# Shared borders between the stages of a mamba, mixture and attention kernel: work moved across eight of them

### What is the reference?

```
c = layernorm_gate(x)                      # causal moving averages, gates, gelu, out projection
h = mamba2(layernorm(c))                   # 8 heads of 64, state 64: in-projection, conv of 4, silu, scan,
                                           # y * silu(z), y * rsqrt(mean(y*y)) * norm_w, out-projection
x = x + (c + h) + gelu(layernorm(c + h) @ w1.T + b1) @ w2.T + b2
s = tanh(x @ W1 + b1) @ v                  # pooling: softmax of s over prefix, postfix or all but itself,
p = softmax(mask(s)) @ x / count(mask)     # as the sequence's prompt type says
logits = -|p - keys|**2 + p @ rw.T + rb    # 16 experts, the best 4 of each token, softmax of their logits
x = x + sum_over_best4(w_e * (gelu(p @ w1_e + b1_e) @ w2_e + b2_e))
u = zX * laplacian_x(x) + zY * laplacian_y(x) + zR * x * (1 - x)
a = softmax(q1 k1) - lambda * softmax(q2 k2)        # 4 heads, causal
x = x + (gamma * rmsnorm_per_head(a @ v) * (1 - 0.4707)) @ Wo.T
t = x @ weight[subject].T + bias[subject]
x = x + gate * expert(t)                   # 8 experts, the best 1 of each token, 320 slots each, relu
```

### What was edited?

Eight places are edited, A to H in the order of the program.

A. The first three turns of the output projection move to the end of the state-space layer's TensorE program. The square of the last tile and the root move behind the third copy of the next stage; the sums go straight to `k.rms`. The first lines below end `ssd_phase` on TensorE and on ScalarE, the last stand in `outmlp_phase` on ScalarE behind copy `i`; `AHEAD` is 3.

```diff
+            for i in range(AHEAD):
+                turn_gated(nc, k, i)
...
             square(NT - 2)
-            square(NT - 1)
-
-            nc.scalar.activation(k.rms[:, :], ss[:, :], ACT.Sqrt, bias=k.eps[:, 0:1], scale=0.25 / DI)
...
+                if i == AHEAD - 1:
+                    nc.scalar.activation(sq[:, :, :], k.yg(NT - 1), ACT.Square,
+                                         accum_out=k.rms[:, NT - 1:NT]).then_inc(k.m_ss, 1)
+                    act.wait_ge(k.m_ss, NT)
+                    nc.scalar.activation(k.rms[:, :], k.rms[:, :], ACT.Sqrt, bias=k.eps[:, 0:1],
+                                         scale=0.25 / DI).then_inc(k.o_sd, 1)
```

```diff
-                nc.gpsimd.tensor_tensor(parts[1][:, :], whole, parts[0][:, :], ALU.subtract).then_inc(k.p_w, 1)
+                for at in range(0, FB * E, W):
+                    piece = slice(at, at + W)
+                    last = nc.gpsimd.tensor_tensor(parts[1][:, piece], whole[:, piece], parts[0][:, piece], ALU.subtract)
+                last.then_inc(k.p_w, 1)
...
-            normalize(NW - 1)
+            root(NW - 1)
             for g in range(NW * FB):
+                if g == 2:
+                    normalize(NW - 1)
...
-                    if g == 4:
+                    if g == LATE + 1:
                         normalized(NW - 1)
...
-                    if g == 3:
+                    if g == LATE:
                         split(NW - 1)
```

E. `route_phase` and `experts_phase` become `mixture_phase`, one block: each engine's routing program (now `route()`) runs straight into its experts' program. Routing's tiles lie in space of other arrays that is free then. Waits that the border did are written out, in GpSimd's program, in TensorE's (one in each job ahead of its down-projection, two ahead of the jobs) and in ScalarE's:

```diff
+            pool.wait_ge(k.r_jobs, 1)
             rest = later_pairs(pool, "pool")
+            pool.wait_ge(k.e_s1, 1)
             for g in range(NT // 2):
+                pool.wait_ge(k.r_boE, g + 1)
                 nc.gpsimd.tensor_tensor(k.X[:, 2 * g:2 * g + 2, 0:E], ...
-            pool.wait_ge(k.e_s1, 1)
...
+                pe.wait_ge(k.r_boE, NT // 2)
...
+            pe.wait_ge(k.r_low, EB)
+            pe.wait_ge(k.r_boE, 5)
...
+            act.wait_ge(k.e_h1, 3)
+            act.wait_ge(k.r_jobs, 1)
```

```diff
             collect(NT - 2)
+            head_scales(nc, k, dve, then, 1, slice(0, SQUARED))
+            scale_heads(nc, k, 0)
             collect(NT - 1)
...
+def squares(nc, k, act, sq, i):
+    act.wait_ge(k.a_att, i + 1)
+    if i:
+        act.wait_ge(k.a_sq, i)
+    for h in range(HEADS):
+        at = slice(h * 64, (h + 1) * 64)
+        last = nc.scalar.activation(sq[:, at], k.att[:, i, at], ACT.Square, accum_out=k.ms[:, i, h:h + 1])
+    last.then_inc(k.a_sq, 1)
...
+            heads(0)
+            for i in range(SQUARED, NT):
+                squares(nc, k, act, sq, i)
+            act.wait_ge(k.a_sq, NT)
+            nc.scalar.activation(k.ms[:, SQUARED:NT, :], k.ms[:, SQUARED:NT, :], ACT.Sqrt, bias=k.eps[:, 0:1],
                                  scale=1.0 / 64).then_inc(k.n_sd, 1)
...
+            scale_heads(nc, k, 1)
+            scale_heads(nc, k, 2)
+            head_scales(nc, k, dve, then, 2, slice(SQUARED, NT))
+            scale_heads(nc, k, 3)
```

More of the change, by code:

```diff
@@ L763, in _, with turn_gated @@
             evacuate(dve, 1)
+AHEAD = 3
+GATED = (0, 1, 2)
+def turn_gated(nc, k, i):
+    for f in range(4):
+        last = nc.tensor.transpose(k.ps[:, GATED[i % 3], f * P:(f + 1) * P], k.yg(i)[:, f, :], k.const("ident"))
+    last.then_inc(k.o_tr, 1)
 def ssd_phase(nc, k):
@@ L1034, in turn @@
             def turn(i):
-                if i >= 3:
-                    pe.wait_ge(k.o_evac, i - 2)
-                for f in range(4):
-                    last = nc.tensor.transpose(ps[:, TR[i % 3], f * P:(f + 1) * P], k.yg(i)[:, f, :],
-                                               k.const("ident"))
-                last.then_inc(k.o_tr, 1)
+                pe.wait_ge(k.o_evac, i - 2)
+                turn_gated(nc, k, i)
             def project(i):
@@ L1102, in _, with root @@
         def _(act):
-            def normalize(w):
+            def root(w):
                 act.wait_ge(k.o_var, w + 1)
@@ L1133, in _ @@
                 if i >= 6 and i % 4 == 2:
+                    root(i // 4 - 1)
                     normalize(i // 4 - 1)
@@ L1453, in scaled @@
                                             ALU.mult).then_inc(k.q_out, 1)
-            own(0)
             inverse(0)
@@ L1780, in _, with route @@
             pool.sem_inc(k.e_s2, 2)
+            def route():
+                at = slice((NW - 1) * W, N)
+                for j in range(EB):
+                    nc.gpsimd.tensor_copy(k.hTh[:, j, at], k.hT[:, j, at]).then_inc(k.r_hi, 1)
+                for j in range(EB):
+                    pool.wait_ge(k.r_hi, EARLY + j + 1)
+                    nc.gpsimd.tensor_tensor(k.hTl[:, j, at], k.hT[:, j, at], k.hTh[:, j, at], ALU.subtract).then_inc(k.r_low, 1)
+            route()
             def split(s, q, loads):
@@ L1823, in _, with route @@
             pe.sem_inc(k.e_down, TILES)
+            def route():
+                pe.wait_ge(k.r_G, 1)
+                for j in range(EB):
+                    for w in range(NW):
+                        last = nc.tensor.matmul(ps[32 * w:32 * w + 32, LG, :], G[:, j, :], k.hT[:, j, w * W:(w + 1) * W],
+                                                start=(j == 0), stop=(j == EB - 1))
+                last.then_inc(k.r_lgT, 1)
+                pe.wait_ge(k.r_k2, 1)
+                for j in range(EB):
+                    last = nc.tensor.matmul(ps[:, KK, 0:E0], k.const("ones"), k2[:, j, :], start=(j == 0),
+                                            stop=(j == EB - 1))
+                last.then_inc(k.r_kk, 1)
+                pe.wait_ge(k.r_lgE, 1)
+                for t in range(4):
+                    last = nc.tensor.transpose(ps[:, LGT, t * P:(t + 1) * P], lgT[:, t * P:(t + 1) * P], k.const("ident"))
+                last.then_inc(k.r_lg, 1)
+                pe.wait_ge(k.r_wd, 1)
+                nc.tensor.matmul(ps[:, CNT, 0:NT * E0], k.const("ones"), k.wE[:, :, :].rearrange("p e i -> p (e i)"),
+                                 start=True, stop=True).then_inc(k.r_cnt, 1)
+                for g in range(NW):
+                    for t in range(4):
+                        last = nc.tensor.transpose(ps[0:E0, TR[g], t * P:(t + 1) * P], k.wE[:, :, 4 * g + t],
+                                                   k.const("ident"))
+                    last.then_inc(k.r_tr, 1)
+                for g in range(NT // 2):
+                    pe.wait_ge(k.r_wT, g // 2 + 1)
+                    if g == 3:
+                        pe.wait_ge(k.r_sel, 1)
+                    for t in range(2):
+                        last = nc.tensor.matmul(ps[:, BO[g], t * E:(t + 1) * E],
+                                                k.wT[:, (2 * g + t) * P:(2 * g + t + 1) * P], k.b2a[:, :], start=(t == 0),
+                                                stop=True, skip_group_check=True)
+                    last.then_inc(k.r_bo, 1)
+                pe.wait_ge(k.r_jobs, 1)
+                k.pe_rows = [[pe.alloc_register(f"row_{q}_{name}") for name in ROW] for q in range(2)]
+                pe.reg_load(k.pe_rows[0], k.jobs[0:1, 0:4])
+                k.pe_pairs = job_entry(pe, k, "pairs", 0, E0 // 2)
@@ L2152, in _ @@
             pool.wait_ge(k.l_ql, EB)
-            for i in range(QZ):
+            for i in range(QZ - 1):
                 place_queries(nc, k, i)
@@ L2296, with head_scales, scale_heads @@
 UNITS = NT * HEADS
+SQUARED = NT - 2
+def squares(nc, k, act, sq, i):
[6 more added lines that the diff above has]
+    last.then_inc(k.a_sq, 1)
+def head_scales(nc, k, dve, then, roots, tiles):
+    dve.wait_ge(k.n_sd, roots)
+    then(nc.vector.reciprocal(k.ms[:, tiles, :], k.ms[:, tiles, :]))
+    then(nc.vector.tensor_scalar(k.ms[:, tiles, :], k.ms[:, tiles, :], 1.0 - LAMBDA_INIT, None, ALU.mult))
+def scale_heads(nc, k, w):
+    tiles = slice(4 * w, 4 * w + 4)
+    heads = k.att[:, tiles, :].rearrange("p i (h d) -> p (i h) d", h=HEADS)
+    scale = k.ms[:, tiles, :].rearrange("p i h -> p (i h)").unsqueeze(2).to_broadcast([P, 4 * HEADS, 64])
+    nc.vector.tensor_tensor(heads, heads, scale, ALU.mult).then_inc(k.z_sc, 1)
 def attention_phase(nc, k):
@@ L2409, in _ @@
         def _(pool):
-            for i in range(QZ, NT):
-                pool.wait_ge(k.a_qk, 2 * HEADS * (i - QZ + 1))
+            for i in range(QZ - 1, NT):
+                if i >= QZ:
+                    pool.wait_ge(k.a_qk, 2 * HEADS * (i - QZ + 1))
                 place_queries(nc, k, i)
```

473 lines of the change are left out of this document (220 added, 253 removed).

### Where does the old version spend its time?

How to read it: one execution, slowest core, us unless ns; L and a number is a source line. 1 busy time by engine, 2 the same in 40 slices (tenths; PEclk the granted TensorE clock), 3 DMA queues, 4 the chain that set the end, 5 groups by cost and what they waited for, 6 DMA issues and landing times. The chain is left out here.

```text
span 1441.6 us, 24764 instructions
## 1 busy us (share of the span) xinstructions
PE 1320.0 (92%) x8550; PEld 1114.6 (77%) x8551; DVE 921.7 (64%) x1715; ACT 764.4 (53%) x1552; POOL 444.2 (31%) x447
## 2 busy tenths in 40 slices
PE   8999699888998789999999999978999898949998
PEld 3465366577894479999999999967788787729997
DVE  5977699846557853354344343366898997445776
ACT  4587867454213156554455555565666675225553
POOL 0000499620000334184035040003322310045885
PEclk9998899989998979999999999989799999979999
DMA  7000000010000023012001000062000000543550
GB/s 248 1 1 8 8 0 2 0 60 1 1 1 1 1 80 154 1 61 113 0 0 58 0 0 0 0 176 69 16 9 8 16 5 10 213 156 119 202 170 18
DMA packets 29293, 71.60 MB, mean 50 GB/s; under 512 B 5539, under 2 KB 14131, under 8 KB 24610
## 3 DMA queue, kind: packets, MB, share of 16 engines
q1 hardware_dynamic: 26914, 64.61, 13.4%
q0 software_dynamic: 2304, 6.03, 1.1%
HBM read 52.51 MB, written 14.19 MB: 46 GB/s over the span
## 5 line engine op out<-in xcount | busy, mean ns | idle before, releaser
L1886 DVE TENSOR_TENSOR ehidl<-hT,ehidh 128x512 fp32r<-128x512 f32 x148 | 132.7, 906 | 140.0 <-ACT ehidh L1869 139.5
L1863 ACT ACTIVATE hT<-ps,eb 128x256 f32<-128x256 f32 x296 | 124.3, 471 | 165.6 <-PE ps L1694 165.6
L2365 PE MATMUL ps<-kp,qz 128*128 128x512 f32 (+3 forms) x384 | 99.8, 390 | 10.3 <-DVE maskb L2447 4.4
L1893 DVE SCALAR_TENSOR_TENSOR X<-ps,wE,X 128x256 f32 x74 | 35.8, 484 | 112.2 <-PE ps L1694 102.7
L2463 DVE TENSOR_REDUCE nmax<-ps 128x1 f32<-128x256 f32 (+7 forms) x128 | 92.0, 753 | 12.1 <-PE ps L2367 10.8
L1869 ACT CAST ehidh<-hT 128x512 fp32r<-128x512 f32 x148 | 91.9, 621 | 4.7
L1694 PE MATMUL ps<-hTh,ew_0h 128*128 x288 | 82.2, 285 | 5.1 <-issue 5.1
L2433 ACT ACTIVATE pr<-ps,nmax 128x256 f32<-128x256 f32 (+7 forms) x86 | 63.5, 741 | 43.2 <-DVE nmax L2463 43.0
L915 POOL TENSOR_TENSOR Gh<-consts,dth 128x1024 fp32r<-128x1024 f32 x16 | 36.1, 2257 | 161.1 <-SPq L771 161.1
L1694 PE MATMUL ps<-hTh,ew_1h 128*128 x304 | 85.6, 282 | 0.0
L1694 PE MATMUL ps<-ew_1h,ehidh 128*128 128x256 f32 x304 | 85.1, 280 | 0.4 <-POOL ew_1l L1806 0.4
(11 more groups left out here) (550 smaller groups left out, 4158.2 us busy)
## 6 DMA issues: line engine op xcount, KB each, us to landing
ew1s<-in_ew_dram SPq DMA_DIRECT2D x8, 1024.0 KB, 4.7
ew2s<-in_ew_dram SPq DMA_DIRECT2D x8, 1024.0 KB, 6.5
fw1s<-in_fw_dram SPq DMA_DIRECT2D x8, 1024.0 KB, 7.2
fw2s<-in_fw_dram SPq DMA_DIRECT2D x8, 1024.0 KB, 9.0
slot_rows<-fill SPq DMA_DIRECT2D x1, 5140.0 KB, 21.3
xr<-slot_rows SPq DMA_DIRECT2D x8, 514.0 KB, 3.9
xT<-in_xT_dram SPq DMA_DIRECT2D x4, 512.0 KB, 7.1
X<-in_x_dram SPq DMA_DIRECT2D x1, 2048.0 KB, 18.2
```

Of the source, the lines that this page charges most:

```text
L1863: nc.scalar.activation(hid[:, f, :], ps[:, f // 2, (f % 2) * JOB:(f % 2 + 1) * JOB], ACT.Gelu, bias=b1[q][:, f:f + 1]).then_inc(k.e_act, 1)
L1886: nc.vector.tensor_tensor(lo[:, f, :], hid[:, f, :], hi[:, f, :], ALU.subtract).then_inc(k.e_lo, 1)
L1893: nc.vector.scalar_tensor_tensor(x, ps[:, DOWN + t, 0:E], wE2[:, bass.ds(e * NT + blk * TILES + t, 1)], x, ALU.mult, ALU.add).then_inc(k.e ...
L2365: nc.tensor.matmul(out[:, at:to], q, k.kp[s % 2][:, f, keys + at:keys + to], start=(part == 0), stop=(part == 1 and to < wide), skip_group ...
```

### What were the times without the change?

| what | value |
|---|---|
| median of three executions | 1443.1 us (1439.0 to 1448.29) |
| the profiled execution | 1443.42 us, its span 1441.6 us |
| mean granted clock of TensorE | 0.945 of full speed |
| TensorE busy | 1320.0 us, 92% |
| VectorE, ScalarE, GpSimd busy | 921.7, 764.4, 444.2 us |

### What was expected?

TensorE, busy 92% of 1441.6 us, was taken to bound the kernel, its idle time lying at stage edges; eight gains summed to -20.1 from 1443.4, giving 1423.3 us, with a range of 1417 to 1435.

### Did it help?

The edit saved 1.5% of the run time.

The changed kernel takes 1422.56 us (median of four, 1421.17 to 1425.29) against 1445.69 of the kernel before beside it: a ratio of 0.9846, with a 95% interval of 0.9801 to 0.9891. Timed again later, in six runs against eleven, it was 1422.41 against 1444.79, 0.9851 (0.9823 to 0.9880). The forecast was 1423.3. The sum came out; several of its terms did not, and a part of the gain has no term. Part of the closeness is luck: the forecast took 20.1 from 1443.4, and beside the changed kernel the kernel before was 2.3 us slower than that, so the measured gain is 23.1 (22.4 in the later timing). The profiled execution is one of 1421.17 us.

The account below looks back on a forecast made before the run.

Parts of the forecast that it names:

- A: State-space layer to output projection: early turns, and ScalarE's root behind three copies, win 4.35 us (3.1 to 5.1).
- B: MLP weight remainders: GpSimd's subtraction in pieces shortens VectorE's shift and ends TensorE's wait, -3.6 us (-1.0 to -4.2).
- C: Start of the MLP: TensorE's wait for the last four normalised tiles goes, -2.5 us (-1.5 to -2.7).
- F: Laplacian to attention: masks, lambda and third placement moved, SP's issues then close the border, -1.1 us (-0.3 to -1.5).
- D: Pooling: spread ahead of the scan, sums' copies ahead of the counts, inverse starts sooner, -1.45 us (-0.5 to -1.5).
- G: Attention to tail: early root for tiles 0 to 13, last two squared on ScalarE, -2.4 us (+0.2 to -4.0).
- H: Tail to capacity: VectorE's subtractions move behind the border, four last scatters need 4.8 instead of 7.0, -2.2 us.
- R4: Rival, nothing reaches the end: each stage behind an edge is held by its own transfers, 1443 us; chance 0.04.
- R1: Rival, the waits come back: each removed wait is replaced by the next one, 1435.2 us; chance 0.16.
- E: Routing to experts without a border: first expert product about 2.6 behind the last routing product, -2.5 us (-1.0 to -3.1).
- R3: Rival: merged stage makes each of 37 expert jobs wait once more; decides from 0.93 us a job, 1457.8; chance 0.04.
- R2: Rival: ScalarE's squares become the tail's wait because Square forces table loads between roots, 1425.9 us; chance 0.08.

Follow-up runs that it names:

- b_whole: Changed kernel with GpSimd's subtraction of the MLP weights whole again (2048 columns each); its two stretches took 18.29 and 24.25 us, 5.2 longer in all.

### Why was the prediction right, step by step?

**The order of reading held.** TensorE's waits lie at the edges, each has its own releaser, and they add: undone one by one, A's root, B, C and F give back 2.4 to 4.1, 5.2, 3.2 and 0.7. D, G and H were not undone; they rest on the comparison of before and after. R4 fell with that, and R1 (the waits come back) but for F, where TensorE's wait kept its length under another name (4.40 and 4.39). That was one of the prediction's signs of being wrong, and the other came true as well: the expert stage is 0.8 longer than before.

**A and D** came out as worked: -4.39 for -4.35, -1.36 for -1.45. D's stretch moves by 2 us with the clock at its front, but its own parts are alike in the thirteen profiles: the wait for the spread is 1.75 (2.07 in one) instead of 3.70, and the inverse comes 13.3 behind the sums instead of 12.7, which makes -1.4. A's second thought, that TensorE idle for 1.9 keeps its clock, is true only at times: of the twelve profiles with that wait of 1.90 the clock behind it stayed at full in seven and fell in five, where the projections took 1.68 longer. The changed kernel again, window behind that border:

```profile
290.00:294.00 4.00, 3.54 (x9) 2.73 (x10) 0.25 (x1) 3.60 (x7) 0.00 (x0) 0.58 0.80 272
```

**B** was mis-sized: -5.2 by b_whole (-5.7 in the table, with the clock behind A's border in it) where the step took -3.6 and -4.2 as its end. The wait went as forecast (3.30). VectorE lost only 0.16, not half a piece, since the shift fell near the end of one; the term for the clock, "up to 0.9 more", counted eight transposes and not the projections and turns behind them, 1.7.

**C** was sized by the one row with the wait, 2.47, and its bound of -2.7 was too near: -3.2.

**E** was near at its own place and came out short for other reasons. The path that the step named, five of the eight copies and TensorE's registers, is the one that the experiments show, and the first product came 2.30 behind the last routing product where it said 2.6, against 5.08 before. The fifth copy stands behind the cast of the first weights, and that behind the landing of `eb1s`, which the step did not see. The stretch gained only 1.8 because routing's first products ran at the low clock in this profile (3.26 against 1.85). Then the jobs took 0.8 longer (2.7 against the same stage with a border), for a reason that stays open; the step had nothing for this. R3 had the place of that loss, 0.02 to 0.07 a job instead of 0.93, but not its cause. The step's job of 10.4 us is also too short: the 386 us of the earlier trace rows are a window inside the stage of 420, and a job is 11.3.

**F** put the border right (SP's four issues) but added a border of 0.3 to them, where 0.66 follows SP's last issue in the trace; what was left was at most 0.7 of 1.1.

**G** gave -3.9 where -2.4 was taken, near the end of -4.0. The step had the path right and its terms too long. The turns started 4.3 sooner, not 4.0, since VectorE ends attention sooner by the last tile's square and sum, which the step named and did not count; the two copies were done 0.7 sooner behind the first turn than it took; and the squares, 0.25 each, ran to the end of the root in 2.4 where 2.8 and 0.3 were added up. The sum also lost 0.3: 1222.3 with 2.8, 0.3 and 0.3 is 1225.7, not 1225.4. In profiles where the clock fell at the first turns the copies came 0.7 later, and G is worth 3.2. R2's loads did not come: Square ran between two roots without one. The Trainium skill's page "ScalarE: Activation LUTs", section "Table sets: the hidden batching unit", does not list Square in the set of Sqrt, and by the trace it needs no set of its own there; and by its section "What ACT_TABLE_LOAD costs" a switch is 2.66 us, where the load at 290.21 follows ScalarE's work without idle time and has its root at 291.51, 1.30 later. (The load of the earlier trace rows, which the prediction read as followed at once, has its next instruction 0.86 behind it; that of the root in the earlier trace rows is followed at once.)

**H** gave -1.64 of -2.2 in the first profile, and -1.6 to -2.4 in the thirteen. The four last scatters took 4.80 as worked (1259.59 to 1264.39), all at 0.97; what was lost in the first profile lies ahead of them (a gap of 1.21 instead of 0.84) and behind (7.64 to the first gathered tile instead of 7.41).

**What no step held** is attention, -2.36. It goes with the granted clock, though that was not tested by itself: the same kernel had 204.63 in another profile, and a version with a better start 210.04. So the sum was right with help. By the table B, C and G came out 2.1, 0.7 and 1.5 better than forecast and attention 2.4; E, F and H came out 1.5, 1.3 and 0.6 worse and the stretch ahead of A 0.7, which makes about -22.6 of -20.1.

### What carries over to other kernels?

Price a border by what each engine does behind its own last instruction there, and ask what stands second: at F it was SP, at E copies that stand behind a cast, which itself waits for a transfer of biases that it does not read. A long GpSimd subtraction holds up a VectorE instruction that reads two tiles of SBUF, as the shift does, for whatever is left of it; cut into pieces it costs at most a piece. Other VectorE instructions ran beside the first whole subtraction (300.09 to 304.64) at their usual length: the residual with one input from PSUM 0.48, the statistics 0.43, the reciprocal 0.16. Do not take the releaser that a profile names for the cause before an edit has moved it: at E it was the remainder, and making that sooner gained nothing. Where gains of 1 or 2 us are compared, compare stages of traces at the same clock, since whole times of one kernel lie 11 us apart here (1419.39 to 1430.34).

### What was not expected of the hardware?

Behind the same wait of 1.90 us TensorE's clock fell in five profiles of twelve and cost 1.7 us each time. The same expert job takes 11.09 or 11.27 us at full clock, in stretches of six jobs, and neither the wait nor the clock explains it. And attention, with VectorE busy for 185 us in each profile, took 204.6 us at a mean granted clock of 0.98 and 210.0 at 0.94, in two versions that differ only ahead of it and at its start. The landing of one small transfer, of 128 x 8 biases, lay anywhere between 7.1 and 10.4 us behind the first bias sum, and the first expert product followed it by 4.7 to 5.0 in every profile whose copies were as in the changed kernel.
